# Earlier copies of the router's ranks, a reordered last token pair, and scatter-adds that skip padding rows

## The diff under test

The PSUM ranks are copied in a function of their own, before the other work of placing a pair. The chunks of weights are spread over the pairs as 4, 7, 8, 8, 8, 8, 8, 13, and pair 3 gets another buffer and a semaphore of its own. In the first pair, one shared third is begun earlier. In the last pair, GpSimd scatters both tiles before its low halves, and loads, splits and TensorE's blocks change order. The scatter-add has a bound, the last token's row, and its table of waits no longer puts a term on tiles that are all padding. In the last step of the second stage TensorE runs 16 small products ahead of its last down product, and the loop of that stage is two steps shorter, with these steps written out.

```diff
-STEP_CHUNKS = (4, 7, 7, 7, 8, 8, 8, 15)
+STEP_CHUNKS = (4, 7, 8, 8, 8, 8, 8, 13)
...
-            at = UNIT - ROW if m == NPAIR - 1 else m % 4 * ROW
+            at = UNIT - ROW if m % 4 == 3 else m % 4 * ROW
...
             sp.wait_ge(tables_ready, 1)
             sp.wait_ge(cleared, 16 * (E + 2))
-            sp.wait_ge(slots_scattered[0], 64 * 4)
-            sp.wait_ge(slots_scattered[1], 64 * 3)
-            sp.wait_ge(slots_scattered[2], 64)
+            for g in range(4):
+                sp.wait_ge(slots_scattered[g], 64 * (3 - g % 2 * 2))
             sp.wait_ge(up_ready, SHARED_UNITS - THIRDS)
+            regroup(0, 0)
+            load_eighth(i + 6)
             load_eighth(i + 7)
+            store_out(NPAIR - 2, 1)
             load_eighth(i + 8)
-            regroup(0, 0)
-            store_out(NPAIR - 2, 1)
-            load_eighth(i + 9)
-            load_eighth(i + 10)
             load_x1(NPAIR - 1, 1)
...
+            scatter(NPAIR - 2, 0)
             third_low_half(NPAIR - 2, 2)
-            scatter(NPAIR - 2, 0)
             scatter(NPAIR - 2, 1)
-            third_low_half(NPAIR - 1, 0)
             scatter(NPAIR - 1, 0)
             scatter(NPAIR - 1, 1)
-            third_low_half(NPAIR - 1, 1)
-            third_low_half(NPAIR - 1, 2)
+            for k in range(THIRDS):
+                third_low_half(NPAIR - 1, k)
...
-                        in_=rows[:, 1 - r, :], in_offset=None, compute_op=ALU.add).then_inc(rows_added[1 - r], 16)
+                        in_=rows[:, 1 - r, :], in_offset=None, bounds_check=T - 1, oob_is_err=False,
+                        compute_op=ALU.add).then_inc(rows_added[1 - r], 16)
...
-            def route_place(m):
+            def route_ranks(m):
 
                 dve.wait_ge(ranks_ready, m + 1)
                 dve.tensor_tensor(ranks[:, :, :].rearrange("p t e -> p (t e)"), ranks_ps,
                                   first_slot[:, :, :].rearrange("p t e -> p (t e)"), ALU.add).then_inc(ranks_left, 1)
+
+            def route_place(m):
+
...
-                tick(dve.tensor_tensor(iota_s[:, :], iota_s[:, :], tab[:, 3, :], ALU.subtract))
-                settle()
-                tick(dve.scalar_tensor_tensor(iota_s[:, :], tab[:, 0, :], float(E), iota_s[:, :], ALU.is_ge, ALU.mult))
-                settle()
                 for p in range(2):
-                    tick(dve.scalar_tensor_tensor(add_after[:, p, :], iota_s[:, :], float(1 - p), tab[:, 3, :],
-                                                  ALU.add, ALU.add))
+                    tick(dve.tensor_scalar(add_after[:, p, :], tab[:, 3, :], float(1 - p), None, ALU.add))
...
                     half_low_half(m - 1)
+                    route_ranks(m - 1)
                 weight_low(i)
...
             weight_low(i + 2)
-            weight_low(i + 3)
+            route_ranks(m)
             route_place(m)
...
+                if last:
+                    warm(16)
                 if not first:
                     slot_down(s - 1, 1 - r, expert(s - 1))
```

More of the change, by code:

```diff
@@ L223, in flamingo_block @@
         rows_added = [sem(f"rows_added{r}") for r in range(2)]
-        slots_scattered = [sem(f"slots_scattered{g}") for g in range(3)]
+        slots_scattered = [sem(f"slots_scattered{g}") for g in range(4)]
         meta_loaded = [sem(f"meta_loaded{r}") for r in range(2)]
@@ L265, in slot_steps @@
                 step(s, s % 2)
-            with eng.Fori(1, SLOT_TILES // 2) as k:
+            with eng.Fori(1, SLOT_TILES // 2 - 1) as k:
                 step(2 * k + 1, 1)
                 step(2 * k + 2, 0)
-            step(SLOT_TILES, 1)
+            for s in range(SLOT_TILES - 2, SLOT_TILES + 1):
+                step(s, s % 2)
         @block.sync
@@ L384, in _ @@
             i = STEP_FIRST[NPAIR - 1] + STAGES
-            for u in range(4):
+            for u in range(3):
                 load_eighth(i + u)
             store_out(NPAIR - 2, 0)
+            load_eighth(i + 3)
             load_eighth(i + 4)
+            load_x1(NPAIR - 1, 0)
             load_eighth(i + 5)
-            load_x1(NPAIR - 1, 0)
-            load_eighth(i + 6)
             sp.wait_ge(tables_ready, 1)
             sp.wait_ge(cleared, 16 * (E + 2))
-            sp.wait_ge(slots_scattered[0], 64 * 4)
-            sp.wait_ge(slots_scattered[1], 64 * 3)
-            sp.wait_ge(slots_scattered[2], 64)
+            for g in range(4):
+                sp.wait_ge(slots_scattered[g], 64 * (3 - g % 2 * 2))
             sp.wait_ge(up_ready, SHARED_UNITS - THIRDS)
+            regroup(0, 0)
+            load_eighth(i + 6)
             load_eighth(i + 7)
+            store_out(NPAIR - 2, 1)
             load_eighth(i + 8)
-            regroup(0, 0)
-            store_out(NPAIR - 2, 1)
-            load_eighth(i + 9)
-            load_eighth(i + 10)
             load_x1(NPAIR - 1, 1)
@@ L419, in _ @@
             load_meta(SLOT_TILES - 3, 0)
-            regroup(SLOT_TILES, 1)
             load_meta(SLOT_TILES - 2, 1)
@@ L494, in scatter @@
                         out=slots_d, out_offset=bass.IndirectOffsetOnAxis(slot_of[:, m, c, t:t + 1], 0),
-                        in_=slot_rows(m, fp32)[:, t, :], in_offset=None).then_inc(slots_scattered[2 if m == NPAIR - 1 else m // 4], 16)
+                        in_=slot_rows(m, fp32)[:, t, :], in_offset=None).then_inc(slots_scattered[m // 4 * 2 + m % 4 // 3], 16)
             def step(m):
@@ L643, in split_eighth @@
                     if e == 4:
-                        act.wait_ge(slots_scattered[0], 64 * 4)
+                        act.wait_ge(slots_scattered[0], 64 * 3)
                     if e == 5:
@@ L654, in split_eighth @@
                     if e == 7:
-                        act.wait_ge(slots_scattered[1], 64 * 3)
-                if e == E - 1 and u == EIGHTHS // 2:
-                    act.wait_ge(slots_scattered[2], 64)
+                        act.wait_ge(slots_scattered[2], 64 * 3)
+                if u == EIGHTHS // 2:
+                    if e == 4:
+                        act.wait_ge(slots_scattered[1], 64)
+                    if e == 7:
+                        act.wait_ge(slots_scattered[3], 64)
                 act.activation(wr[:, e, 0, u * CHUNK:(u + 1) * CHUNK], stage[:, i % STAGES, :], ACT.Copy, scale=WSCALE)\
@@ L700, in step @@
                 split_eighth(i)
-                third_tanh(m, 0)
-                if m == 0:
-                    prep_keys(3)
+                if m:
+                    third_tanh(m, 0)
                 for u in range(1, c - 4):
@@ L750, in _ @@
             square_sims(1)
-            for c in range(2, 6):
-                shared_high(c)
+            shared_high(2)
+            shared_high(3)
+            third_tanh(0, 0)
+            shared_high(4)
+            prep_keys(3)
+            shared_high(5)
             exp_sims(1)
@@ L766, in _ @@
             split_eighth(i + 4)
+            third_tanh(m, 1)
             split_eighth(i + 5)
-            third_tanh(m, 1)
             split_eighth(i + 6)
+            third_high(m, 1)
+            third_tanh(m, 2)
             split_eighth(i + 7)
[L771 to L774, removed]
             third_high(m, 2)
-            for u in range(i + 10, EXPERT_CHUNKS):
+            for u in range(i + 8, EXPERT_CHUNKS):
                 split_eighth(u)
@@ L1083, in step @@
                 attention_add(n)
-                third_gate(m, 0)
-                if m:
+                if m == 0:
+                    attention_var(n)
+                else:
+                    third_gate(m, 0)
                     half_low_half(m - 1)
+                    route_ranks(m - 1)
                 weight_low(i)
@@ L1089, in step @@
                     shared_low(4)
-                attention_var(n)
-                third_hidden(m, 0)
+                else:
+                    attention_var(n)
+                    third_hidden(m, 0)
                 attention_norm(n)
@@ L1117, in step @@
                     shared_low(6)
+                third_gate(m, 2)
+                if m == NPAIR - 2:
+                    route_ranks(m)
+                weight_low(i + c - 2)
                 if m == NPAIR - 2:
                     route_place(m)
-                third_gate(m, 2)
-                weight_low(i + c - 2)
                 third_hidden(m, 2)
@@ L1149, in _ @@
             attention_logits(1)
+            third_gate(0, 0)
             attention_top(1)
+            third_hidden(0, 0)
             shared_low(3)
@@ L1170, in _ @@
             weight_low(i + 2)
-            weight_low(i + 3)
+            route_ranks(m)
             route_place(m)
             shared_out(m - 1, 0)
+            weight_low(i + 3)
+            slot_counts()
             weight_low(i + 4)
-            slot_counts()
+            third_gate(m, 1)
             weight_low(i + 5)
-            third_gate(m, 1)
+            third_hidden(m, 1)
+            slot_tables()
             weight_low(i + 6)
[L1179 to L1182, removed]
```

(16 more changed lines are left out.)

## The program it belongs to

```
x = x + tanh(g_xattn) * softmax(layernorm_affine(q kv^T))        # attention, 4 x 512 tokens, H = 512
x = x + tanh(g_ffn) * ffn(layernorm(x))
def ffn(x):                          # T = 2048 tokens
    scores = softmax(x @ gate_weight.T)                          # E = 8 experts
    topk_w, topk_idx = top_k(scores, 2); topk_w /= topk_w.sum()
    y = sum over the 2 chosen experts of topk_w * swiglu(x, w_gate[e], w_up[e], w_down[e])   # F = 352
    return y + swiglu(x, sw_gate, sw_up, sw_down)                # shared expert, 2F = 704
```

## The kernel as it stood

| what | value |
|---|---|
| median of three runs | 509.98 us (507.32 to 510.22) |
| profiled execution, and its span | 511.15 us, 508.6 us |
| busy over the span, TensorE / VectorE / ScalarE / GpSimd | 92% / 69% / 36% / 36% |
| from 145 to 180 us: TensorE / VectorE busy | 33.02 / 30.85 of 35 us |
| from 250 to 270 us: TensorE busy, granted clock | 14.45 of 20 us, 0.91 |
| from 320 to 485 us: TensorE busy in its windows | 40.00 of 40, 39.95 of 40, 50.00 of 50, 35.00 of 35 us |
| from 485 us to the end: TensorE busy, granted clock | 11.74 of 24 us, 0.79 |

### One profiled run, no edit

How to read it: one execution, slowest core, us unless ns; L and a number is a source line. 1 busy time by engine, 2 the same in 40 slices (tenths; PEclk the granted TensorE clock), 3 DMA queues, 4 the chain that set the end, 5 groups by cost and what they waited for, 6 DMA issues and landing times.

```text
span 508.6 us, 11972 instructions
## 1 busy us (share of the span) xinstructions
PE 467.1 (92%) x3348; PEld 304.1 (60%) x3349; DVE 351.1 (69%) x787; ACT 182.8 (36%) x370; POOL 184.7 (36%) x184
## 2 busy tenths in 40 slices
PE   6985989999998989999779999999999999999982
PEld 5552757667675748686535565666556566566640
DVE  2568799898989898887956556566656556656550
ACT  2694746565565555544411111111111111111110
POOL 2010406162534435345402343344334334434341
PEclk9997999999999989999989999999999999999996
DMA  7991236585858565658753455445554645555543
GB/s 245 413 405 66 85 124 200 179 253 183 278 163 284 199 193 172 214 175 275 230 168 60 76 88 100 85 84 84 87 100 81 109 84 84 91 96 88 101 64 42
DMA packets 59709, 77.68 MB, mean 153 GB/s; under 512 B 12064, under 2 KB 32672, under 8 KB 59168
## 3 DMA queue, kind: packets, MB, share of 16 engines
q1 hardware_dynamic: 51504, 58.43, 37.5%
q0 software_dynamic: 8176, 18.88, 19.8%
HBM read 47.33 MB, written 29.96 MB: 152 GB/s over the span
## 4 chain that ended last, share of the span: by engine, by line
PE 52%; DVE 22%; issue 7%; POOL 5%; DMA 5%; SPq 4%; ACT 3%; POOLq 0%; DVEq 0%; ACTq 0%
PE d_ps L1461 14%; PE g_ps L1444 14%; PE u_ps L1444 13%; DVE wr L841 5%; DMA wr<-x 3%; SPq L275 3%; PE u_ps L1322 3%; PE sim_ps L1452 3%; POOL slots_d L493 2%; PE g_ps L1322 2%; DVE wr L950 2%; DVE wr L936 2%; DVE mask L991 2%; PE xt_ps L1322 2%; DVE stats_x L905 1%
## 5 line engine op out<-in xcount | busy, mean ns | idle before, releaser
L549 POOL DMA_INDIRECT out<-rows,meta x39 | 60.7, 1558 | 72.1 <-DMA out<-rows,meta 37.4
L1461 PE MATMUL d_ps<-wr,stage 128*128 x351 | 83.7, 384 | 0.9 <-DVE stage L892 0.9
L1444 PE MATMUL u_ps<-wr,slots_t 128*128 x468 | 83.3, 315 | 0.0
L1444 PE MATMUL g_ps<-wr,slots_t 128*128 x468 | 77.0, 315 | 5.0 <-issue 4.0
L1222 DVE TENSOR_SCALAR rows<-d_ps,meta,ffn_gate 128x512 f32<-128x512 f32 x39 | 31.6, 809 | 54.8 <-PE d_ps L1461 37.8
L1444 PEld LDWEIGHTS g_ps<-wr,slots_t 128*128 128x128 f16 x468 | 45.4, 98 | 36.1 <-issue 11.0
L468 POOL TENSOR_TENSOR stage<-act_h,stage 128x352 f16<-128x352 f32 x39 | 32.9, 842 | 82.9 <-ACT stage L696 82.9
L696 ACT ACTIVATE stage<-act_h 128x352 f16<-128x352 f32 x39 | 19.4, 496 | 115.3 <-DVE act_h L886 115.3
L1322 PE MATMUL u_ps<-ring,ws 128*128 128x256 f16 x480 | 56.4, 273 | 4.3 <-DVE act_h L869 2.8
L1461 PEld LDWEIGHTS d_ps<-wr,stage 128*128 128x128 f16 x351 | 34.7, 99 | 37.9 <-issue 2.4
L1444 PEld LDWEIGHTS u_ps<-wr,slots_t 128*128 128x128 f16 x468 | 44.6, 99 | 20.9
(11 more groups left out here) (196 smaller groups left out, 613.5 us busy)
## 6 DMA issues: line engine op xcount, KB each, us to landing
stage<-wsrc SPq DMA_DIRECT2D x64, 272.0 KB, 3.2
ring<-slots_d SPq DMA_DIRECT2D x160, 64.0 KB
wr<-ssrc SPq DMA_DIRECT2D x4, 1088.0 KB, 20.0
wr<-xT SPq DMA_DIRECT2D x4, 1024.0 KB, 13.9
wr<-x SPq DMA_DIRECT2D x8, 512.0 KB, 5.2
x_d<-wr SPq DMA_DIRECT2D x16, 256.0 KB, 4.5
rows<-x_d SPq DMA_DIRECT2D x16, 256.0 KB, 4.1
out<-rows SPq DMA_DIRECT2D x16, 256.0 KB, 2.2
```

The lines of the kernel that those rows point to most:

```text
L549: pool.indirect_dma_start(out=out, out_offset=bass.IndirectOffsetOnAxis(meta[:, 1 - r, 0:1].bitcast(i32), 0), in_=rows[:, 1 - r, :], in_of ...
L1444: mm = pe.matmul(ps[:, 0:F], xs[:, a, c, :], w[:, b, at + c * F:at + (c + 1) * F], start=(c == 0 and i == 0), stop=(c == HC - 1 and i == 2))
L1461: mm = pe.matmul(d_ps[:, p, :], act_t[:, p, a, c, :], w[:, b, DOWN + c * H:DOWN + (c + 1) * H], start=(c == 0 and i == 0), stop=(c == FC - ...
```

## A guess before measuring

The prediction took TensorE to run the sorted tiles without gaps, with VectorE almost as full in the pairs. Terms of 4, 3, 1.5 and 1 us summed to 9.5 us off 510, about 500.5 us, range 495 to 507.

## Measured

New time over old: 0.9869, so faster.

The changed kernel takes 502.39 us (501.76 to 503.61, four runs) against 509.68 us (507.32 to 510.22): a ratio of 0.9869 with a 95% interval of 0.9832 to 0.9905, or 7.3 us. The profiled execution took 502.32 us with a span of 500.4 us. The spans of the two profiles differ by 8.2 us, more than the medians, as the profiled execution of the kernel before was 1.5 us above its median.

A forecast was written before the change was run, and what follows sets the result against it.

The forecast's parts named there:

- 4 us from the earlier copy of the ranks: In the pairs: TensorE's six waits for VectorE's copy of the ranks, 6.0 us, nearly go; 4 us counted.
- 3 us at the seam: Before the first sorted tile: the chain from last scatter to last weight chunk ends 3 us or more earlier; 3 us counted.
- 1.5 us from the clock of the last down product: At the end: small products fill the idle time before the last down product, which took 3.65 us against 2.11; 1.5 us.
- 1 us from skipped padding: After GpSimd's last instruction, 6.4 us to the span's end: an all-padding last tile has its rows skipped; perhaps 1 us.
- part comes back as other waits: In the pairs: VectorE is almost as full as TensorE and two pairs get one more chunk, so 4 of 6.0 us counted.
- no more than the idle 3.6 us: At the seam: the gain is capped by TensorE's 3.6 us idle before its first sorted tile, since earlier shared products remain.
- nothing is won there: In the long run of sorted tiles: TensorE has no gaps and the 39 tiles keep their products, so no gain.
- the slower scatter-add that the forecast named as a danger: In the sorted tiles: bounded scatter-add costs GpSimd much more than 1.55 us; 0.3 us per tile beyond TensorE gives about 512 us.

## Looking back

### Why the sum held and most of its terms did not

The time of 502.39 us lay within the forecast range of 495 to 507 us, and the gain was 7.3 us where 9.5 us were summed. The terms were: 4 us from the earlier copy of the ranks, 3 us at the seam between the pairs and the sorted tiles, 1.5 us from the clock of the last down product, 1 us from skipped padding. That the sum came near is in part luck: the largest term failed, and a gain that the sum did not have took its place. The main cause of the gain is the new order of work in the first and in the last pair: with both orders put back the kernel took 507.08 us, and TensorE's time through the pairs, from the first shared gate product to the last shared down products, was then 225.61 us, as in the kernel before (225.31 us), and not the 219.30 us of the changed kernel.

**The ranks, 4 us: this step failed.** The forecast took TensorE's wait for the ranks, 6.0 us in six parts, for time on the path. With the copy moved alone the kernel took 508.62 us beside 509.46 us, a ratio of 0.9988 (0.9963 to 1.0013). The 6.0 us went, and waits for VectorE's hidden products of a pair's last third rose from 1.0 to 7.4 us and those for its counts from 1.0 to 2.5 us. VectorE's work sets the pace there: a pair took 26.5 us with seven chunks of weights to split and 27.3 us with eight, and in the changed kernel's trace 1.7 us that TensorE lost to its clock in the first pair were made good by the logits of pair 2. (VectorE itself waits for ScalarE's part of the split, 6.7 us from 78 to 212 us, so the loop that sets the pace may hold both.) The forecast named this ("part comes back as other waits") and sized it at a third; from pair 1 on it was all. The two chunks added to earlier pairs were a cost too: with them and the early ranks, and both orders as before, the logits of pair 6 came 135.66 us after those of pair 1, against 134.20 us with the early ranks alone.

**The first pair, not in the sum: the step that was missing.** In the kernel before, TensorE stood 4.5 us in the first pair until ScalarE had copied transposed keys, and the eight products behind that wait took 6.06 us at a lower clock (granted 0.60 from 46 to 53 us, 1.00 in the changed kernel). ScalarE now copies the keys earlier, and the eight products take 3.68 us without a wait. With the first pair's order put back, the changed kernel took 506.18 us, 3.8 us more (3.1 us by the ratios to the kernel before in each comparison). The forecast counted only the ranks in the pairs and had no term for the new order of the first.

**The seam, 3 us: about right in size, wrong in its bound.** The forecast said that no more than the idle 3.6 us ahead of the first sorted tile could be won, as the shared products before it remain. They remain, but 3.0 us of waits stood between them in the kernel before:

```profile
247.91 1.48 PE L1322 MATMUL u_ps<-ring,ws 128*128 128x256 f16 x12 [1.45 <-DVE act_h L866]
249.81 2.76 PE L1363 MATMUL d_ps<-ws,hid_t 128*128 128x512 f16 x12 [0.41 <-POOL hid_t L457]
253.70 0.82 PE L1363 MATMUL d_ps<-ws,hid_t 128*128 128x512 f16 x3 [1.13 <-POOL hid_t L462]
```

The new order of the last pair brought these to one wait of 0.36 us:

```profile
248.06 0.82 PE L1372 MATMUL d_ps<-ws,hid_t 128*128 128x512 f16 x3 [0.36 <-POOL hid_t L460]
```

With the last pair's order put back the kernel took 505.89 us, 3.5 us more (2.3 us by the ratios). The chain from the last scatter to the last chunk did shorten: with the old order of the last pair but the other parts of the change, two chunks fewer among them, the wait for the first sorted tile was 0.7 to 0.8 us in place of over 3 us. That it was the chunks and not pair 3's buffer was not tried. In the new order TensorE comes sooner and waits 2.2 us, 1.4 us less than before.

**The end, 1.5 and 1 us: both terms were wrong, and their sum was nearly right.** The slow down product (3.65 us) was not on the path: the last scatter-add had to wait for the one before it to land. In the trace of the kernel before with only the ranks moved, the product took 2.11 us, and the end still came 13.66 us after its start, against 13.72 us. The skip is what shortened the end, but not behind GpSimd's last instruction, where the forecast had put it (6.1 us to the end of the span, 6.4 us before): without the bound the last scatter-add was released by the landing of the one before it, with it no longer. It started 4.3 us after the start of the last down product in place of 5.5 us, and the end comes 12.0 us after that start, against 13.3 us in the changed kernel without the bound.

**The sorted tiles, "nothing is won there": they lost 2.2 us.** In the four traces with skipping, the sorted tiles took 228.2 to 228.8 us from the second tile's first gate product to the last down product, in the six without it 225.3 to 226.5 us. A bound set so high that it skips nothing took 225.4 us, so the bounded instruction isn't the cause, and neither is the slower scatter-add that the forecast named as a danger: GpSimd's instruction stayed at 1558 ns. In the time the skip came out even within the noise: 502.20 us without it (one execution of 513.47 us left out), 502.39 us with it. What in skipping, or in the table of waits that goes with it, costs the 2 us stays open; the waits of 0.3 to 0.4 us that TensorE shows at some tiles are not all of it, as with the last pair's order put back there were three, 1.0 us in all, at 228.8 us.

The times split the gain less cleanly than the traces. The new first pair put alone into the kernel before gave 0.7 us (-0.6 to 2.2), while its trace shows 2.6 us less in the pairs. With the earlier ranks added to it the gain was 2.9 us (1.3 to 4.4), while the pairs took the same in the trace (222.71 and 222.68 us). What the ranks add to the new first pair is therefore not settled by the times; the traces show nothing. The last pair's order was only taken out of the changed kernel, and not put alone into the one before.

### What to carry to other kernels

To take away a wait of a nearly full engine for another nearly full engine may gain nothing while the second has as much to do: here 6.0 us of waits were removed and came back under other names. Look first for long single waits on an engine that has room (here 4.5 us for ScalarE in the first pair), and read the waits inside the work ahead of a seam, not only the gap at it. Before counting a slow instruction near the end, look whether what follows it waits for something else.

### What the runs showed that was not expected

- TensorE's clock after a wait differed between traces, and not by the length of the wait. The first product of the sorted tiles followed a wait of 3.55 us and its tile took 6.30 us in the kernel before; after 3.16 us, with the ranks moved, it took 4.63 us; after 2.13 us, with a bound on the scatter-adds that skips nothing, 6.31 us again. That is 1.7 us on one tile. The granted clock from 250 to 270 us was 0.91 in the kernel before and 1.00 in the changed one.
- In the slow last down product of the kernel before, the weight loads stand 0.42 to 0.43 us apart, where the product before it has its nine loads in 1.76 us, about 0.2 us apart: half the speed, which is the lower of the two clock levels (1.2 and 2.4 GHz).

```profile
495.77 0.15 PEld L1461 LDWEIGHTS d_ps<-wr,stage 128*128 128x128 f16 x1 [0.28 <-issue]
496.19 0.15 PEld L1461 LDWEIGHTS d_ps<-wr,stage 128*128 128x128 f16 x1 [0.28 <-issue]
496.62 0.15 PEld L1461 LDWEIGHTS d_ps<-wr,stage 128*128 128x128 f16 x1 [0.27 <-issue]
```

  The Trainium skill, "TensorE: Matmul & The Clock Gate", section "Wait — 56ns, not 53.3ns?", gives 426.7 ns from start to start for 512 columns at 1.2 GHz; the trace agrees.
- A scatter-add whose 128 rows are all skipped still sends 144 packets, but of next to no bytes (144 packets and 0.26 MB for one that adds them to the spare rows, in the kernel before), and lands 2.7 us after its issue where that one takes 4.7 us. The DMA view of the last 9 us of the changed kernel:

```profile
DMA packets 144, 0.00 MB, mean 0 GB/s; under 512 B 144, under 2 KB 144, under 8 KB 144
...
out<-rows,meta POOLq DMA_INDIRECT x1, 2.7
```

  The end of the span came 6.1 us after GpSimd's last instruction all the same, against 6.4 us before.
